# Dispatches without a wait per tile, and cosine attention with the first routing in two token halves

## Chip, cores and metric

One core of one Trainium2 chip. The metric is the device time of one launch in microseconds (us). The kernel before takes 2,576.53 us, the median of 3 runs (2,570.8 to 2,576.98).

## What is computed

Eight layers, each added to a stream `x` of 16 sequences x 256 tokens x 128 features (4,096 tokens, float32), each after a layer norm: cosine attention, a mixture of experts, a gated recurrence (GLRU), the same mixture of experts again, a Mamba-like layer, a channel mix, rotary attention, a channel mix. The two that matter here:

```python
# cosine attention: sequences are independent of each other
q, k, v = heads(norm(x) @ w_qkv)                  # 8 heads of 8 features
attn = softmax(8 * l2norm(q) @ l2norm(k).T, causal)
x = x + (attn @ v) @ w_out

# mixture of experts: 160 experts, each token goes to its best 8
probs = sigmoid(x @ router_w.T + expert_bias)
top_w, top_idx = top_k(probs, 8);  top_w = 2.5 * top_w / sum(top_w)
routed = sum over the 8 of top_w * (silu(x @ w_gate[e].T) @ w_down[e].T)
x = x + routed + silu(x @ w_gate_shared.T) @ w_down_shared.T
```

## The kernel before

`x` stays on chip as 32 tiles of 128 tokens; a step is 4 tiles (two sequences), and the mixture works in two halves of 16 tiles. For each half Vector and Tensor route the tokens and give each (token, expert) pair a row in a table in HBM. GpSimd then dispatches: for each tile, 8 indirect DMAs write its rows into `slot_rows`; before the next tile it waits until those of the last one have landed. The experts of a half run over the table (loads of `slot_rows` and of expert weights, three products, a store to `slot_results`) once its dispatch is through, and GpSimd gathers the results back by indirect DMA, which Vector sums into `x`. Cosine attention runs all 8 steps first, and a barrier of all engines ends it; then come both routings. GpSimd's program is in order: dispatch half 0, dispatch half 1, gather half 0, gather half 1, and the same for the second mixture, whose routings lie between and behind the GLRU steps.

Of the kernel before, what the change touches and what calls it, by code (L numbers as in the profile page):

```python
# [6 lines left out]
BF16 = mybir.dt.bfloat16  # L7
# [46 lines left out]
def program(nc, a):  # L54
    ctx = ExitStack()
    with ctx:
# [25 lines left out]
        both_eps = sb("both_eps", [P, 1])  # L82
        ones = sb("ones", [P, P])
# [4 lines left out]
        GLRU_AT = 17808  # L88
# [103 lines left out]
        Qs = view([P, 32, HROWS], BF16)  # L192
        Ks = view([P, 32, HROWS], BF16)
        QT = view([P, 2, 2, 4, SEQ], BF16)
        KT = view([P, 2, 2, 4, SEQ], BF16)
        VP = view([P, 2, TPI, 8, 32])
        PR = view([P, 2, 4, 384])
        REC = view([P, SEQ])
        OT = view([P, SEQ])
        a_link = signal("a_link", 6)  # L200
# [23 lines left out]
        def cos_vector(dve, layer):  # L224
            def front(s):
                front_stats(dve, s, layer)
                front_scale(dve, s, layer)
# [39 lines left out]
            def add(i):  # L267
                dve.wait_ge(a_y.sem, a_y.at(0, i))
                xs = X[:, bass.ds(i * TPI, TPI), :].rearrange("p t d -> p (t d)")
                dve.tensor_tensor(xs, psum[:, 0, :], xs, ALU.add).then_inc(a_x.sem, 1)  # L270

            def step(i, u, first=False, left=STEPS):

                if left >= 1:
                    normal(i + 1)
                if not first:
                    add(i - 1)
                if left >= 3:
                    front(i + 3)
                if left >= 1:  # L280
                    keys(i + 1, 1 - u)
                if left >= 2:
                    squares(i + 2)
                divide(i)

            front(0)
            squares(0)
            normal(0)
            front(1)
            keys(0, 0)  # L290
            squares(1)
            front(2)
            step(0, 0, first=True)
            step(1, 1)
            with dve.Fori(1, STEPS // 2 - 2) as i2:
                for u in range(2):
                    step(i2 * 2 + u, u)
            for i in range(STEPS - 4, STEPS):
                step(i, i % 2, left=STEPS - 1 - i)
            add(STEPS - 1)  # L300
            dve.wait_ge(a_x.sem, a_x.end(0))

# [14 lines left out]
        def cos_scalar(act, layer):  # L317
# [33 lines left out]
            def step(i, u, left=STEPS):  # L351
                weigh(i, 0)
                weigh(i, 1)
                if left >= 2:
                    tokens(i + 2)
                weigh(i, 2)
                if left >= 2:
                    projected(i + 2)
                if left >= 1:
                    rows(i + 1)  # L360
                weigh(i, 3)
                if left >= 1:
                    queries(i + 1, 1 - u)
                if left >= 2:
                    roots(i + 2)

            tokens(0)
            projected(0)
            roots(0)
            rows(0)  # L370
            queries(0, 0)
            tokens(1)
            projected(1)
            roots(1)
            with act.Fori(0, STEPS // 2 - 2) as i2:
                for u in range(2):
                    step(i2 * 2 + u, u)
            for i in range(STEPS - 4, STEPS):
                step(i, i % 2, left=STEPS - 1 - i)

        def cos_gpsimd(pool, layer):
            pool.memset(VP, 0.0).then_inc(constants, 1)
            pool.memset(Qs, 0.0).then_inc(constants, 1)
            pool.memset(Ks, 0.0).then_inc(constants, 1)
            pool.wait_ge(constants, 17)

            def norm(s):
                inverse_deviations(pool, s, layer, second=EPS)

            def values(s, u):  # L390

                pool.wait_ge(a_qkv.sem, a_qkv.at(0, s))
                pool.wait_ge(a_av.sem, a_av.before(0, s - 1))
                stand(pool)
                for n in range(4):
                    pool.tensor_copy(VP[:, u, :, n:8:4, DH * n:DH * n + DH],
                                     QKV[:, :, 128:192].rearrange("p t (h d) -> p t h d", d=DH)[:, :, n:8:4, :]).then_inc(a_vp.sem, 1)

            norm(0)
            values(0, 0)  # L400
            norm(1)
            values(1, 1)
            norm(2)
            with pool.Fori(0, STEPS // 2 - 2) as i2:
                for u in range(2):
                    norm(i2 * 2 + u + 3)
                    values(i2 * 2 + u + 2, u)
            norm(STEPS - 1)
            values(STEPS - 2, 0)
            values(STEPS - 1, 1)  # L410
# [44 lines left out]
        def cos_tensor(pe, layer):  # L455
            pe.wait_ge(constants, 17)
# [53 lines left out]
            def step(i, u, first=False, left=STEPS):  # L510
                scores(i, u, 0)
                scores(i, u, 1)
                if not first:
                    output(i - 1)
# [16 lines left out]
            front_tensor(pe, 0, layer)  # L531
            project(0)
            pe.wait_ge(a_qkv.sem, a_qkv.at(0, 0))
            transposes(0)
            front_tensor(pe, 1, layer)
            pe.wait_ge(a_qt.sem, a_qt.at(0, 0))
            pe.wait_ge(a_kt.sem, a_kt.at(0, 0))
            project(1)
            step(0, 0, first=True)
            step(1, 1)  # L540
            with pe.Fori(1, STEPS // 2 - 2) as i2:
                for u in range(2):
                    step(i2 * 2 + u, u)
            for i in range(STEPS - 4, STEPS):
                step(i, i % 2, left=STEPS - 1 - i)
            output(STEPS - 1)
# [1205 lines left out]
        OWN_END = view([P, NE])  # L1752
        OWN = view([P, NE])
# [4 lines left out]
        XNH = view([P, TILES, D])  # L1758
# [4 lines left out]
        EWB = view([P, UNROLL, GROUP, EW])  # L1763
# [4 lines left out]
        assert used[0] >= GLRU_AT + 7 * W  # L1768
        STAYS = view([P, STAYING, OWN_W])
# [4 lines left out]
        cleared = semaphore("cleared")  # L1774
        blocked = semaphore("blocked")
        stays = semaphore("stays")
# [245 lines left out]
        def dispatch(pool, run, h):  # L2022

            for t in range(HTILES * h, HTILES * h + HTILES):
                pool.wait_ge(e_xn.sem, e_xn.at(run, t // TPI))
                pool.wait_ge(s_idx.sem, s_idx.at(run, t // TPI))
                if t % HTILES:
                    pool.wait_ge(d_rows[h][(t - 1) % TPI].sem, d_rows[h][(t - 1) % TPI].at(run, (t - 1) % HTILES // TPI))
# [171 lines left out]
        def experts_tensor(pe, run, h):  # L2200
# [28 lines left out]
            def weights_in(g):  # L2229
                if GROUP_ORDER[g] in STAY:  # L2230
                    pe.wait_ge(stays, 16 * 4)
                    return
# [46 lines left out]
        def middle_vector(dve):  # L2279
# [3 lines left out]
            own_tiles(dve)  # L2283
            for h in range(HALVES):
                route_half(dve, 0, h, nothing)
# [52 lines left out]
        def middle_scalar(act):  # L2338

            for h in range(HALVES):  # L2340
                route_scalar(act, 0, h)
            for h in range(HALVES):
                experts_scalar(act, 0, h)
# [7 lines left out]
        def middle_gpsimd(pool):  # L2351

            pool.wait_ge(cleared, 16 * HALVES)
            for run in range(2):
                for h in range(HALVES):
                    dispatch(pool, run, h)
# [3 lines left out]
        def middle_tensor(pe):  # L2360
# [9 lines left out]
            pe.wait_ge(constants, 14)  # L2370
            for h in range(HALVES):
                route_tensor(pe, 0, h, nothing)
# [38 lines left out]
        def barriers(layers):  # L2411

            return sum(k not in ("moe", "glru") for k in LAYERS[:layers])

        def finish(eng, layer):

            eng.drain().then_inc(phase_done, 1)
            if layer == 0:
                eng.wait_ge(loaded_all, 16 * (len(weights) - FIRST_WEIGHTS))
# [5 lines left out]
        def _(sp):  # L2425
# [11 lines left out]
            sp.dma_start(block_of[:, 0:INTER], whole[:, 0:INTER]).then_inc(blocked, 16)  # L2437
            sp.dma_start(block_of[:, INTER:, 0:INTER], whole[:, INTER:, 0:INTER]).then_inc(blocked, 16)
            sp.dma_start(block_of[:, INTER:, INTER:], whole[:, 0:INTER, INTER:]).then_inc(blocked, 16)
            pair_of = a["expert_w"].rearrange("(n u p) c -> u p n c", u=2, p=P)  # L2440

# [4 lines left out]

            pairs_brought = slice(STAYING * GROUP // 2, NE // 2)
            own_parts(own_blocks.rearrange("p (n c) -> p n c", c=2 * D)[:, pairs_brought], pairs_brought, blocked)
            own_parts(STAYS.rearrange("p n (m c) -> p (n m) c", c=2 * D), slice(0, STAYING * GROUP // 2), stays)
            sp.wait_ge(constants, 14)  # L2450
            for h in range(2):
                sp.dma_start(slot_rows[h].rearrange("(p r) d -> p (r d)", p=P).rearrange("p (n z) -> p n z", z=512),
                             zeros[:].unsqueeze(1).broadcast_to([P, SLOT_TILES * D // 512, 512])).then_inc(cleared, 16)
            sp.wait_ge(blocked, 16 * 7)
# [9 lines left out]
        def _(dve):  # L2464
            begin(dve)
            cos_vector(dve, 0)
            finish(dve, 0)
# [11 lines left out]
        def _(act):  # L2479
            act.dma_start(X[:], a["x"].rearrange("(t p) d -> p t d", p=P)).then_inc(loaded, 16)  # L2480
            begin(act)
            cos_scalar(act, 0)
            finish(act, 0)
# [11 lines left out]
        def _(pool):  # L2495
# [8 lines left out]
            pool.memset(both_eps[:], EPS * RMS_EPS).then_inc(constants, 1)  # L2504
            pool.memset(ones[:], 1.0).then_inc(constants, 1)
# [5 lines left out]
            finish(pool, 0)  # L2511
# [10 lines left out]
        def _(pe):  # L2522
            begin(pe)
            cos_tensor(pe, 0)
            finish(pe, 0)
# [100 lines left out]
```

## Time and profile before

| | before |
|---|---|
| median of 3 runs | 2,576.53 us |
| the profiled execution | 2,582.02 us, span 2,580.2 us |
| busy: PE, DVE, ACT, POOL | 1,596.3 / 1,357.6 / 960.1 / 1,075.6 us |
| indirect writes of the dispatches (L2031) | x512, 509.1 us busy, 462.9 us idle before them |
| indirect reads of the gathers (L2042) | x512, 491.7 us busy, 204.0 us idle before them |
| last value products of cosine steps 4 to 8 (L448) begin at | 120.42, 140.97, 161.35, 181.74, 204.43 us |
| slots of half 0 complete, DVE begins to route half 1 | 317.59 us |
| slots of the first 4 tiles of half 1 | about 401 us |
| dispatch of half 0, half 1 (first run), issue | 288 to 485 us, 485 to 713 us |
| half 1's experts (first run) on PE | 717 to 888 us |
| dispatch of half 0, half 1 (second run), issue | 1,066 to 1,262 us, 1,262 to 1,493 us |
| experts of half 0 (second run) begin on PE | 1,268.66 us |
| starts of two indirect writes in a row, no wait between | 1.26 us apart |

PE is TensorE, DVE VectorE, ACT ScalarE, POOL GpSimd. The lower half gives starts and ends in us from the start of the span. An indirect DMA on POOL is the time in which GpSimd makes its descriptors; the transfer lands later. Idle time counts only where the engine is the one that others wait for.

### The profile page before, as it was taken

How to read it: one execution, taken by the hardware profiler on the slowest of the kernel's cores; microseconds unless marked ns; L12 is line 12 of the kernel's file. 1: busy time of each engine (PE TensorE's matmuls, PEld its weight loads, DVE VectorE, ACT ScalarE, POOL GpSimd, SP SyncE). 2: the span in 40 equal slices, each digit the busy share in tenths (PEclk: the TensorE clock that was granted, in tenths of full speed). 3: DMA queues.
4: the chain of work that ended last, by engine and by line, in shares of the span. 5: the costliest groups of instructions: out<-in, count | busy, mean ns of one | idle time of the engine just before them, and what ended most of it. 6: DMA issues, size and time to landing. Idle time of an engine off the chain costs nothing.

```text
span 2580.2 us, 40678 instructions
## 1 busy us (share of the span) xinstructions
PE 1596.3 (62%) x14020; PEld 1100.8 (43%) x14020; DVE 1357.6 (53%) x3644; ACT 960.1 (37%) x1757; POOL 1075.6 (42%) x1177
## 2 busy tenths in 40 slices
PE   3875250388378754455378368744255688888885
PEld 2554140256256544244256256522144334545453
DVE  3546881242135558668243135566346656776646
ACT  2662010133134441231134134337994234444434
POOL 2000366655577577666654577477403000000001
PEclk9897555688789875565589779975677669998997
DMA  7995111499599811211389589911100000000001
GB/s 227 236 390 206 44 43 43 139 304 342 194 310 357 283 53 50 65 42 43 121 292 356 207 267 351 328 52 49 32 1 1 1 1 1 2 1 1 1 2 33
DMA packets 276793, 352.97 MB, mean 137 GB/s; under 512 B 68624, under 2 KB 161104, under 8 KB 276432
## 3 DMA queue, kind: packets, MB, share of 16 engines
q10 hardware_dynamic: 83984, 153.13, 16.7%
q1 hardware_dynamic: 159840, 130.08, 16.6%
q0 software_dynamic: 32768, 67.17, 8.2%
q8 instruction: 114, 1.87, 0.3%
q14 instruction: 87, 0.71, 0.1%
HBM read 201.35 MB, written 167.51 MB: 143 GB/s over the span
## 4 chain that ended last, share of the span: by engine, by line
PE 29%; DVE 16%; POOL 14%; DMA 13%; issue 12%; ACT 12%; SPq 2%; ACTq 0%; POOLq 0%; DVEq 0%
POOL slot_rows L2031 14%; DMA slot_rows<-arena,SLOTS 7%; ACT arena L1144 5%; DMA arena<-expert_blocks 5%; PE psum L448 4%; PE psum L1595 2%; PE psum L2258 2%; PE psum L2248 2%; PE psum L1576 2%; DVE X L2010 2%; PE psum L432 2%; PE psum L2209 2%; PE psum L427 1%; ACT arena L1446 1%; SPq L2125 1%
## 5 line engine op out<-in xcount | busy, mean ns | idle before, releaser
L2031 POOL DMA_INDIRECT slot_rows<-arena,SLOTS x512 | 509.1, 994 | 462.9 <-issue 266.2
L2042 POOL DMA_INDIRECT arena<-slot_results,SLOTS x512 | 491.7, 960 | 204.0 <-issue 151.8
L1994 DVE COPY arena<-psum 128x512 f32<-128x512 f32 x288 | 196.9, 690 | 589.3 <-PE psum L2258 476.1
L2085 ACT ACTIVATE arena<-psum 128x512 f32<-128x512 f32 x288 | 172.0, 597 | 660.6 <-PE psum L2248 328.6
L2209 PE MATMUL psum<-ident,arena 128*128 128x128 f32 x1152 | 210.0, 311 | 229.9 <-DMA arena<-slot_rows 229.0
L169 POOL TENSOR_SCALAR rstd<-mv 128x4 f32<-128x4 f32 x32 | 6.8, 212 | 615.0 <-DVE mv L581 614.7
L2248 PE MATMUL psum<-arena 128*64 128x128 f32 x2304 | 207.2, 305 | 81.1 <-DMA arena<-expert_blocks 79.3
L2209 PEld LDWEIGHTS psum<-ident,arena 128*128 128x128 f32 x1152 | 135.7, 154 | 273.1 <-issue 129.2
L2258 PE MATMUL psum<-arena 64*128 64x128 f32 x2304 | 221.8, 315 | 23.0 <-DVE arena L1994 23.0
L2258 PEld LDWEIGHTS psum<-arena 64*128 64x128 f32 x2304 | 164.6, 202 | 76.8 <-issue 73.2
L2248 PEld LDWEIGHTS psum<-arena 128*64 128x64 f32 x2304 | 131.6, 147 | 139.7 <-DMA arena<-expert_blocks 94.2
L2010 DVE SCALAR_TENSOR_TENSOR X<-arena,WEIGHTS,X 128x128 f32<-128x128 f32 x512 | 179.9, 353 | 16.4 <-DMA arena<-slot_results,SLOTS 0.3
L1144 ACT ACTIVATE arena<-arena 128x1 f32<-128x1 f32 x510 | 150.0, 294 | 16.3
L1337 DVE TENSOR_REDUCE arena<-psum 128x1 f32<-128x128 f32 x256 | 74.2, 290 | 101.3 <-PE psum L1595 96.1
L606 PE MATMUL psum<-ident,XN 128*128 128x128 f32 x192 | 40.5, 349 | 140.7 <-DVE XN L594 121.5
L2092 ACT ACTIVATE arena<-psum 128x256 f32<-128x256 f32 x288 | 110.3, 383 | 43.1 <-PE psum L2258 30.7
L1446 ACT ACTIVATE arena<-psum 128x1536 f32<-128x1536 f32 x64 | 92.8, 1449 | 79.9 <-PE psum L432 79.9
L1338 DVE TENSOR_REDUCE arena<-psum 128x1 f32<-128x256 f32 x256 | 106.1, 414 | 0.0
L448 PE MATMUL psum<-arena 128*32 128x256 f32 (+1 forms) x1536 | 96.1, 358 | 8.6 <-ACT arena L1446 5.3
L606 PEld LDWEIGHTS psum<-ident,XN 128*128 128x128 f32 x192 | 28.5, 179 | 154.2 <-issue 80.3
L448 PE MATMUL psum<-arena,ones 128*32 128x256 f32 (+1 forms) x1536 | 91.3, 343 | 0.0
L427 PE MATMUL psum<-arena 51*128 51x256 bf16 (+1 forms) x384 | 65.0, 286 | 40.1 <-ACT arena L349 22.5
(253 smaller groups left out, 3051.3 us busy)
## 6 DMA issues: line engine op xcount, KB each, us to landing
arena<-slot_rows ACTq DMA_DIRECT2D x288, 256.0 KB
slot_results<-arena ACTq DMA_DIRECT2D x288, 256.0 KB
arena<-expert_blocks SPq DMA_DIRECT2D x512, 96.0 KB
slot_rows<-zeros SPq DMA_DIRECT2D x2, 18432.0 KB, 80.6
arena<-own_blocks SPq DMA_DIRECT2D x44, 256.0 KB, 6.2
slot_rows<-arena,SLOTS POOLq DMA_INDIRECT x512, 2.2
arena<-slot_results,SLOTS POOLq DMA_INDIRECT x512
expert_blocks<-in_expert_w SPq DMA_DIRECT2D x1, 7680.0 KB, 26.9
```

The lines of the kernel that those rows point to most:

```text
L448: mm = pe.matmul(psum[32 * r:32 * r + 32, 3, 256 * half + lo:256 * half + hi], ones4[:, head_of(n, r) % 4, :] if half else vp(kt, head_of( ...
L1144: act.activation(H[:, g, t:t + 1], U[:, g, t:t + 1], ACT.Tanh, bias=H[:, g, t - 1:t]).then_inc(m_h[g], 1)
L1446: act.activation(PR2[:, g % 2], psum[:, 4:8, 0:384], ACT.Exp, scale=DH ** -0.5).then_inc(r_exp.sem, 1)
L1994: dve.tensor_copy(YSB[:, p].rearrange("p (c h) d -> p h c d", h=2), psum[:, first:first + 2, 0:256].rearrange("p h (c d) -> p h c d", c=2) ...
L2010: dve.scalar_tensor_tensor(X[:, t, :], GATHERED[:, j, k], WEIGHTS[:, t, k:k + 1], X[:, t, :], ALU.mult, ALU.add).then_inc(g_sum.sem, 1)
L2031: pool.indirect_dma_start(out=slot_rows[h], out_offset=bass.IndirectOffsetOnAxis(ap=slots_of(t, k), axis=0), in_=XNH[:, t], in_offset=None ...
L2042: pool.indirect_dma_start(out=GATHERED[:, n % TPI, k], out_offset=None, in_=slot_results[h], in_offset=bass.IndirectOffsetOnAxis(ap=slots_ ...
L2085: act.activation(XSBT[:, g % 2], psum[:, g % 2, :], ACT.Copy).then_inc(c_xt.sem, 1)
L2092: act.activation(HEB[:, g % 2], psum[:, 2 + 5 * (g % 2), 0:256], ACT.Silu).then_inc(c_he.sem, 1)
L2209: mm = pe.transpose(psum[:, p % 2, P * q:P * q + P], XSB[:, p, q], ident[:])
L2248: mm = pe.matmul(psum[lo:lo + INTER, 2 + 5 * (p % 2), o:o + P], gate_of(g, q), XSBT[:, p % 2, P * q:P * q + P], start=True, stop=True, ski ...
L2258: mm = pe.matmul(psum[:, 3 + 2 * (p % 2) + q % 2, c:c + P], HEB[lo:lo + INTER, p % 2, c:c + P], down_of(g, q), start=True, stop=True, skip ...
```

## The change

- A dispatch no longer waits for the previous tile's DMAs; what reads `slot_rows` waits for all of them, as before.
- `cos_vector`, `cos_scalar` and `cos_tensor` take a range of steps, with loops unrolled and a pipeline fill of their own. Order: cosine steps 0 to 3, routing and slots of half 0, cosine steps 4 to 7, routing and slots of half 1. The barrier behind the cosine layer is gone, so GpSimd can dispatch half 0 beside the second four steps.
- GpSimd does nothing in the cosine steps any more: the padded copy of V goes to Vector (`padded`), the inverse deviation to Scalar (`deviations`, a square root) and Vector (`invert`, a reciprocal).
- Views in the arena move so that both layers' buffers live side by side; each half of `slot_rows` is cleared with a semaphore of its own, half 0 ahead of the copies of the expert weights.

```diff
-        GLRU_AT = 17808
+        GLRU_AT = 10320
...
-        def cos_vector(dve, layer):
-            def front(s):
+        def cos_vector(dve, layer, begin, end):
+            def stats_of(s):
                 front_stats(dve, s, layer)
+
+            def scale(s):
+                invert(dve, s, layer)
                 front_scale(dve, s, layer)
...
+            def padded(s):
+
+                dve.wait_ge(a_qkv.sem, a_qkv.at(0, s))
+                dve.wait_ge(a_av.sem, a_av.before(0, s - 1))
+                for n in range(4):
+                    dve.tensor_copy(VP[:, s % 2, :, n:8:4, DH * n:DH * n + DH],
+                                    QKV[:, :, 128:192].rearrange("p t (h d) -> p t h d", d=DH)[:, :, n:8:4, :]).then_inc(a_vp.sem, 1)
...
+            for i in range(begin, end):
+                step(i)
+            add(end - 1)
+            dve.wait_ge(a_x.sem, a_x.at(0, end - 1))
...
-        def cos_scalar(act, layer):
+        def cos_scalar(act, layer, begin, end):
+            def spread(s):
+                deviations(act, s, layer, first_eps[:, 0:1], EPS)
...
-            def norm(s):
-                inverse_deviations(pool, s, layer, second=EPS)
...
             for t in range(HTILES * h, HTILES * h + HTILES):
                 pool.wait_ge(e_xn.sem, e_xn.at(run, t // TPI))
                 pool.wait_ge(s_idx.sem, s_idx.at(run, t // TPI))
-                if t % HTILES:
-                    pool.wait_ge(d_rows[h][(t - 1) % TPI].sem, d_rows[h][(t - 1) % TPI].at(run, (t - 1) % HTILES // TPI))
                 stand(pool)
...
-            own_tiles(dve)
             for h in range(HALVES):
+                cos_vector(dve, 0, HSTEPS * h, HSTEPS * h + HSTEPS)
+                if h == 0:
+                    own_tiles(dve)
+                dve.wait_ge(loaded_all, 16 * (len(weights) - FIRST_WEIGHTS))
                 route_half(dve, 0, h, nothing)
                 slots(dve, 0, h)
...
             for h in range(HALVES):
+                cos_scalar(act, 0, HSTEPS * h, HSTEPS * h + HSTEPS)
                 route_scalar(act, 0, h)
...
-            pool.wait_ge(cleared, 16 * HALVES)
             for run in range(2):
                 for h in range(HALVES):
+                    pool.wait_ge(cleared[h], 16)
                     dispatch(pool, run, h)
...
             for h in range(HALVES):
+                cos_tensor(pe, 0, HSTEPS * h, HSTEPS * h + HSTEPS)
+                pe.wait_ge(loaded_all, 16 * (len(weights) - FIRST_WEIGHTS))
                 route_tensor(pe, 0, h, nothing)
                 count(pe, 0, h)
...
+            sp.wait_ge(constants, CONSTANTS)
+            clear(0)
+            sp.dma_start(block_of[:, 0:INTER], whole[:, 0:INTER]).then_inc(blocked, 16)
+            sp.dma_start(block_of[:, INTER:, 0:INTER], whole[:, INTER:, 0:INTER]).then_inc(blocked, 16)
+            sp.dma_start(block_of[:, INTER:, INTER:], whole[:, 0:INTER, INTER:]).then_inc(blocked, 16)
...
+            clear(1)
```

## Rows read from the trace of the kernel before

**Rows 1.** Waits of POOL: engine, line, waited for, us in total, times, longest.
```profile
POOL slot_rows L2031 <- DMA slot_rows<-arena,SLOTS: 194.3, 58, 6.3
```
**Rows 2.** Chain (first row) and timelines of POOL and PE, first run: start, us.
```profile
211.50 3.11 DVE arena L1827 x16
...
288.25 1.22 POOL L2031 DMA_INDIRECT slot_rows<-arena,SLOTS  x1 [111.89 <-issue]
...
490.01 2.96 PE L2209 MATMUL psum<-ident,arena 128*128 128x128 f32 x12 [88.34 <-DMA arena<-slot_rows]
...
669.64 0.72 PE L2258 MATMUL psum<-arena 64*128 64x128 f32 x8 [0.44 <-DVE arena L1994]
```
**Rows 3.** Timeline of POOL, and the chain in the second run.
```profile
892.88 1.00 POOL L2042 DMA_INDIRECT arena<-slot_results,SLOTS  x1 [19.43 <-DMA slot_results<-arena]
...
1495.53 4.21 DMA arena<-slot_rows
1672.64 13.89 issue
```

More of the change, by code:

```diff
@@ L82, in program @@
         both_eps = sb("both_eps", [P, 1])
+        first_eps = sb("first_eps", [P, 1])
+        CONSTANTS = 15
         ones = sb("ones", [P, P])
@@ L191, in program @@
         HML = view([P, 64, 3, DH], BF16)
-        Qs = view([P, 32, HROWS], BF16)
-        Ks = view([P, 32, HROWS], BF16)
         QT = view([P, 2, 2, 4, SEQ], BF16)
         KT = view([P, 2, 2, 4, SEQ], BF16)
-        VP = view([P, 2, TPI, 8, 32])
         PR = view([P, 2, 4, 384])
@@ L199, in program @@
         OT = view([P, SEQ])
+        assert used[0] <= GLRU_AT + 7 * W
+        used[0] = GATHER_AT
+        Qs = view([P, 32, HROWS], BF16)
+        Ks = view([P, 32, HROWS], BF16)
+        VP = view([P, 2, TPI, 8, 32])
         a_link = signal("a_link", 6)
@@ L268, in add, with step @@
                 dve.wait_ge(a_y.sem, a_y.at(0, i))
-                xs = X[:, bass.ds(i * TPI, TPI), :].rearrange("p t d -> p (t d)")
+                xs = X[:, i * TPI:i * TPI + TPI, :].rearrange("p t d -> p (t d)")
                 dve.tensor_tensor(xs, psum[:, 0, :], xs, ALU.add).then_inc(a_x.sem, 1)
-            def step(i, u, first=False, left=STEPS):
+            def padded(s):
[4 more added lines that the diff above has]
+                                    QKV[:, :, 128:192].rearrange("p t (h d) -> p t h d", d=DH)[:, :, n:8:4, :]).then_inc(a_vp.sem, 1)
+            def step(i):
+                left = end - 1 - i
                 if left >= 1:
                     normal(i + 1)
-                if not first:
+                if left >= 2:
+                    scale(i + 2)
+                if i > begin:
                     add(i - 1)
                 if left >= 3:
-                    front(i + 3)
+                    stats_of(i + 3)
                 if left >= 1:
-                    keys(i + 1, 1 - u)
+                    keys(i + 1, (i + 1) % 2)
                 if left >= 2:
@@ L284, in step @@
                 divide(i)
[L286 to L301, printed above, removed]
+                if left >= 2:
+                    padded(i + 2)
+            dve.wait_ge(constants, CONSTANTS + 3)
+            stats_of(begin)
+            scale(begin)
+            stats_of(begin + 1)
+            squares(begin)
+            padded(begin)
+            normal(begin)
+            scale(begin + 1)
+            stats_of(begin + 2)
+            keys(begin, begin % 2)
+            squares(begin + 1)
+            padded(begin + 1)
+            for i in range(begin, end):
+                step(i)
+            add(end - 1)
+            dve.wait_ge(a_x.sem, a_x.at(0, end - 1))
         def psum_b16(bank):
@@ L349, in weigh, with step @@
                 act.activation(PR[:, n % 2], psum[:, 4:8, 0:384], ACT.Exp, scale=8.0).then_inc(a_exp.sem, 1)
-            def step(i, u, left=STEPS):
+            def step(i):
+                left = end - 1 - i
                 weigh(i, 0)
@@ L362, in step @@
                 if left >= 1:
-                    queries(i + 1, 1 - u)
+                    queries(i + 1, (i + 1) % 2)
                 if left >= 2:
                     roots(i + 2)
[L367 to L379, printed above, removed]
+                if left >= 3:
+                    spread(i + 3)
+            act.wait_ge(constants, CONSTANTS + 3)
+            spread(begin)
+            tokens(begin)
+            projected(begin)
+            roots(begin)
+            spread(begin + 1)
+            rows(begin)
+            queries(begin, begin % 2)
+            tokens(begin + 1)
+            projected(begin + 1)
+            roots(begin + 1)
+            spread(begin + 2)
+            for i in range(begin, end):
+                step(i)
         def cos_gpsimd(pool, layer):
@@ L384, in cos_gpsimd @@
             pool.memset(Ks, 0.0).then_inc(constants, 1)
-            pool.wait_ge(constants, 17)
-            def norm(s):
-                inverse_deviations(pool, s, layer, second=EPS)
[L390 to L410, printed above, removed]
         def rows_of(x, u, k):
@@ L453, in weigh_values, with cos_tensor @@
             return mm
-        def cos_tensor(pe, layer):
-            pe.wait_ge(constants, 17)
+        def cos_tensor(pe, layer, begin, end):
+            pe.wait_ge(constants, CONSTANTS + 3)
             def project(s):
@@ L508, in output, with step @@
                 mm.then_inc(a_y.sem, 1)
-            def step(i, u, first=False, left=STEPS):
+            def step(i):
+                u, left = i % 2, end - 1 - i
                 scores(i, u, 0)
                 scores(i, u, 1)
-                if not first:
+                if i > begin:
                     output(i - 1)
@@ L529, in step @@
                 values(i, u, 3)
[L531 to L546, printed above, removed]
+            front_tensor(pe, begin, layer)
+            project(begin)
+            pe.wait_ge(a_qkv.sem, a_qkv.at(0, begin))
+            transposes(begin)
+            front_tensor(pe, begin + 1, layer)
+            pe.wait_ge(a_qt.sem, a_qt.at(0, begin))
+            pe.wait_ge(a_kt.sem, a_kt.at(0, begin))
+            project(begin + 1)
+            for i in range(begin, end):
+                step(i)
+            output(end - 1)
         def earlier(layer):
@@ L1751, in program @@
         INCL = view([P, NE])
-        OWN_END = view([P, NE])
-        OWN = view([P, NE])
         DELTA = view([P, NE])
@@ L1757, in program @@
         JUNK2 = view([P, GROUP, NE], BF16)
-        XNH = view([P, TILES, D])
         EXT = view([P, W])
@@ L1762, in program @@
         RSTD = view([P, HTILES])
-        EWB = view([P, UNROLL, GROUP, EW])
         assert used[0] == GLRU_AT
@@ L1768, in program @@
         assert used[0] >= GLRU_AT + 7 * W
+        EWB = view([P, UNROLL, GROUP, EW])
+        OWN_END = view([P, NE])
+        OWN = view([P, NE])
+        XNH = view([P, TILES, D])
         STAYS = view([P, STAYING, OWN_W])
@@ L1773, in program @@
         GATHERED = view([P, TPI, TOPK, D])
-        cleared = semaphore("cleared")
+        cleared = [semaphore(f"cleared{h}") for h in range(HALVES)]
         blocked = semaphore("blocked")
-        stays = semaphore("stays")
         e_stat = signal("e_stat", HTILES, HALVES)
@@ L2230, in weights_in @@
                 if GROUP_ORDER[g] in STAY:
-                    pe.wait_ge(stays, 16 * 4)
+                    pe.wait_ge(blocked, 16 * 11)
                     return
@@ L2340, in middle_scalar @@
             for h in range(HALVES):
+                cos_scalar(act, 0, HSTEPS * h, HSTEPS * h + HSTEPS)
                 route_scalar(act, 0, h)
+            act.wait_ge(loaded_all, 16 * (len(weights) - FIRST_WEIGHTS))
             for h in range(HALVES):
@@ L2368, in experts @@
                 pe.wait_ge(c_ysb.sem, c_ysb.end(HALVES * run + 1))
-            pe.wait_ge(constants, 14)
+            pe.wait_ge(constants, CONSTANTS)
             for h in range(HALVES):
+                cos_tensor(pe, 0, HSTEPS * h, HSTEPS * h + HSTEPS)
+                pe.wait_ge(loaded_all, 16 * (len(weights) - FIRST_WEIGHTS))
                 route_tensor(pe, 0, h, nothing)
@@ L2411, in barriers @@
         def barriers(layers):
-            return sum(k not in ("moe", "glru") for k in LAYERS[:layers])
+            return sum(k not in ("cos", "moe", "glru") for k in LAYERS[:layers])
         def finish(eng, layer):
             eng.drain().then_inc(phase_done, 1)
-            if layer == 0:
-                eng.wait_ge(loaded_all, 16 * (len(weights) - FIRST_WEIGHTS))
             eng.wait_ge(phase_done, ENGINES * barriers(layer + 1))
@@ L2436, in _, with clear @@
             block_of = expert_blocks.rearrange("(e p) c -> e p c", p=P)
-            sp.dma_start(block_of[:, 0:INTER], whole[:, 0:INTER]).then_inc(blocked, 16)
-            sp.dma_start(block_of[:, INTER:, 0:INTER], whole[:, INTER:, 0:INTER]).then_inc(blocked, 16)
-            sp.dma_start(block_of[:, INTER:, INTER:], whole[:, 0:INTER, INTER:]).then_inc(blocked, 16)
             pair_of = a["expert_w"].rearrange("(n u p) c -> u p n c", u=2, p=P)
+            def clear(h):
+                sp.dma_start(slot_rows[h].rearrange("(p r) d -> p (r d)", p=P).rearrange("p (n z) -> p n z", z=512),
+                             zeros[:].unsqueeze(1).broadcast_to([P, SLOT_TILES * D // 512, 512])).then_inc(cleared[h], 16)
             def own_parts(rows, pairs, done):
@@ L2445, in own_parts @@
                     sp.dma_start(rows[INTER * u:INTER * (u + 1), :, 2 * INTER:], pair_of[u, 0:INTER, pairs, INTER:]).then_inc(done, 16)
+            sp.wait_ge(constants, CONSTANTS)
[3 more added lines that the diff above has]
+            sp.dma_start(block_of[:, INTER:, INTER:], whole[:, 0:INTER, INTER:]).then_inc(blocked, 16)
             pairs_brought = slice(STAYING * GROUP // 2, NE // 2)
             own_parts(own_blocks.rearrange("p (n c) -> p n c", c=2 * D)[:, pairs_brought], pairs_brought, blocked)
[L2449 to L2454, printed above, removed]
+            own_parts(STAYS.rearrange("p n (m c) -> p (n m) c", c=2 * D), slice(0, STAYING * GROUP // 2), blocked)
+            clear(1)
+            sp.wait_ge(blocked, 16 * 11)
             for run in range(2):
@@ L2465, in _ @@
             begin(dve)
-            cos_vector(dve, 0)
-            finish(dve, 0)
             middle_vector(dve)
@@ L2481, in _ @@
             begin(act)
-            cos_scalar(act, 0)
-            finish(act, 0)
             middle_scalar(act)
@@ L2504, in _ @@
             pool.memset(both_eps[:], EPS * RMS_EPS).then_inc(constants, 1)
+            pool.memset(first_eps[:], EPS * EPS).then_inc(constants, 1)
             pool.memset(ones[:], 1.0).then_inc(constants, 1)
@@ L2510, in _ @@
             cos_gpsimd(pool, 0)
-            finish(pool, 0)
             middle_gpsimd(pool)
@@ L2523, in _ @@
             begin(pe)
-            cos_tensor(pe, 0)
-            finish(pe, 0)
             middle_tensor(pe)
```

## The prediction, made before the change was run

> What bounds the stretch is a chain of stages in which the dispatches count twice. GpSimd issues the 512 indirect writes of the dispatches and waits 194.3 us in all for the last tile to land [rows 1]. The first dispatch begins at 288.25 us, the experts of half 0 at 490.01 us, when it is through; they are finished at about 670 us [rows 2]. The second dispatch, slowed by the same waits, holds the experts of half 1 until 717 us, and the second gather begins at 892.88 us. In the second run the second dispatch ends so late that half 1 gets its first rows at 1495.53 us, and the stage ends at 1672.64 us [rows 3].
>
> The change, first run. Eight cosine steps end at 211.50 us, and 76.7 us of routing stand before the first dispatch [rows 2]. By the table a step takes 20.6 us, so four end near 129 us; first dispatch at about 205 us. An issue without the wait takes 1.26 us, a tile 10.1 us: this dispatch ends near 370 us. Vector and Tensor finish half 0's slots near 235 us, need about 110 us for the other four cosine steps with their new fill (estimate: 113 us from 16 to 129), and 84 us for the second routing. So the half 0 experts start near 437 us, held by the routing and no longer by GpSimd: 53 us earlier. Their 182 us grow to about 189 by the denser indirect writes; the second dispatch, 430 to 600 us, is done before them, and half 1 follows without the 45 us gap: 626 to 798 us instead of 717 to 888. That is 90 us.
>
> Second run: the dispatch starts at 976 us, takes 167 instead of 196 us, and the routing of half 1 is ready just then, so half 0 starts at 1149 us. With the second dispatch (231 us before) down to 170, it hides behind the experts: half 1 from 1336 to 1510 us instead of 1498 to 1672. In all 162 us come off: 2,415 us, and a little for longer cosine steps on Vector and Scalar.
>
> It would end slower if unwaited indirect writes clogged the DMA engines so that each of the four expert stages took 45 us more and the second cosine half stood on the path: then about 2,600 us.
>
> Predicted 2,420 us, 2,390 to 2,465; faster 0.96, within 0.3% 0.02, slower 0.02.

## The result, and the profile after

The changed kernel takes 2,392.12 us (median of 4 runs, 2,391.33 to 2,401.65) against 2,576.7 us for the kernel before beside it: a ratio of 0.930, 95% interval 0.927 to 0.932. The profiled execution has a span of 2,390.7 us (before 2,580.2), so the trace has 189.5 us to account for (184.6 by the medians: the profiled execution of the kernel before was 5 us above its median).

The waits of POOL in the changed kernel; columns as in [rows 1]. L2025 is the indirect write of the dispatch (L2031 before), L2036 the indirect read of the gather (L2042 before):

```profile
POOL slot_rows L2025 <- issue: 333.7, 509, 178.8
POOL arena L2036 <- issue: 152.1, 494, 1.9
POOL arena L2036 <- DMA slot_results<-arena: 87.8, 4, 26.9
POOL slot_rows L2025 <- DVE SLOTS L1981: 48.1, 2, 39.8
```

The row of [rows 1], 194.3 us for landing rows, has no counterpart. Two others came: GpSimd now waits for slots (48.1 us in all, 39.8 of them ahead of the second dispatch), and its waits for the experts' last stores went from 2 with 42.8 us to 4 with 87.8 us. The longest "issue" row, 178.8 us, is the idle time ahead of the first dispatch.

Timelines of the changed kernel, POOL and then PE, at the places that answer to [rows 2] and [rows 3]: start, duration, operation, in brackets the idle time before and what ended it.

```profile
201.08 1.22 POOL L2025 DMA_INDIRECT slot_rows<-arena,SLOTS  x1 [178.77 <-issue]
...
408.58 0.96 POOL L2025 DMA_INDIRECT slot_rows<-arena,SLOTS  x1 [39.81 <-DVE SLOTS L1981]
...
601.01 0.98 POOL L2036 DMA_INDIRECT arena<-slot_results,SLOTS  x1 [26.91 <-DMA slot_results<-arena]
...
781.41 1.00 POOL L2036 DMA_INDIRECT arena<-slot_results,SLOTS  x1 [20.14 <-DMA slot_results<-arena]
...
955.16 1.00 POOL L2025 DMA_INDIRECT slot_rows<-arena,SLOTS  x1 [8.34 <-DVE SLOTS L1981]
```
```profile
417.71 0.66 PE L2203 MATMUL psum<-ident,arena 128*128 128x128 f32 x2 [0.60 <-issue]
...
601.01 0.90 PE L2203 MATMUL psum<-ident,arena 128*128 128x128 f32 x3 [6.25 <-DMA arena<-slot_rows]
...
1127.06 1.30 PE L2203 MATMUL psum<-ident,arena 128*128 128x128 f32 x5 [2.84 <-DMA arena<-slot_rows]
...
1311.84 0.91 PE L2203 MATMUL psum<-ident,arena 128*128 128x128 f32 x3 [6.31 <-DMA arena<-slot_rows]
```

Each PE row is the first product of one half's experts. Before, the same four began at 490.01 ([rows 2]), 717.14, 1,268.66 and 1,497.4 us:

```profile
717.14 2.98 PE L2209 MATMUL psum<-ident,arena 128*128 128x128 f32 x12 [46.79 <-DMA arena<-slot_rows]
...
1268.66 1.94 PE L2209 MATMUL psum<-ident,arena 128*128 128x128 f32 x8 [30.41 <-DMA arena<-slot_rows]
...
1497.40 1.97 PE L2209 MATMUL psum<-ident,arena 128*128 128x128 f32 x8 [49.25 <-DMA arena<-slot_rows]
```

Each stood behind a long wait for dispatched rows (88.3, 46.8, 30.4 and 49.3 us). Now none does: the first begins 0.6 us after the last placing product of PE, and the other three wait 2.8 to 6.3 us. The second gather starts at 781.41 instead of 892.88 us (111.5 us earlier), the second run's first dispatch at 955.16 instead of 1,066.02 us (110.9), and the chain of the changed kernel reaches the stage's end at 1,484.40 instead of 1,672.64 us (188.2):

```profile
1475.19 4.14 DMA arena<-expert_blocks
1484.40 13.73 issue
1499.90 5.47 PE psum L1194 x8
```

So the first run gives 111 us, the second another 77 us, and what follows takes as long as before (907.6 us before, 906.3 after, span minus the stage's end).

Busy time in stretches of the changed kernel, in the order PE, PEld, DVE, ACT, POOL, then PE clock, DMA share, GB/s. The stretches are the first four cosine steps, slots and placing of half 0, the second four cosine steps, and the four expert stages:

```profile
16.00:123.00 107.00, 67.45 (x905) 46.58 (x905) 49.47 (x137) 54.77 (x63) 5.29 (x3) 0.89 0.97 327
201.00:232.00 31.00, 4.48 (x20) 1.30 (x20) 24.61 (x64) 0.13 (x1) 24.76 (x21) 0.50 1.05 403
232.00:332.00 100.00, 68.33 (x911) 47.42 (x912) 48.39 (x127) 54.65 (x63) 75.98 (x79) 0.84 0.17 54
418.00:597.00 179.00, 147.51 (x1440) 108.85 (x1438) 69.09 (x117) 71.65 (x145) 119.49 (x121) 0.90 0.96 329
601.00:778.00 177.00, 146.85 (x1440) 107.49 (x1440) 91.15 (x200) 70.37 (x144) 121.54 (x128) 0.91 0.99 338
1127.00:1307.00 180.00, 148.89 (x1440) 109.77 (x1440) 69.15 (x117) 71.29 (x145) 123.55 (x125) 0.89 0.96 331
1312.00:1484.00 172.00, 142.12 (x1440) 104.14 (x1440) 91.35 (x200) 69.96 (x144) 121.01 (x128) 0.94 1.00 348
```

The third line is the overlap that the split makes: 76 us of GpSimd's descriptor making beside a PE that is busy for 68 of 100 us. The last four lines are the expert stages, which themselves hardly changed: from the start of PE's first to that of its last products 176.3, 175.9, 177.8 and 171.1 us, before 179.6, 171.3, 178.8 and 173.8 us, at a DMA share of 0.96 to 1.00 now and 0.93 to 1.00 before. The time came from starting them sooner.

### The profile page after: what moved, and what is told of

The parts are those of the page before. It is cut to its first block, busy times and chain, and to the rows that moved or that the text cites. A ratio compares the mean times of both kernels' runs of the same rounds, so it can differ in the third digit from the quotient of the medians.

```text
span 2390.7 us, 40537 instructions
## 1 busy us (share of the span) xinstructions
PE 1590.1 (67%) x14020; PEld 1098.1 (46%) x14020; DVE 1362.6 (57%) x3684; ACT 958.3 (40%) x1762; POOL 1060.8 (44%) x1130
## 4 chain that ended last, share of the span: by engine, by line
PE 37%; DVE 21%; ACT 14%; DMA 12%; issue 8%; SPq 4%; POOL 2%; ACTq 0%; DVEq 0%; POOLq 0%
DMA arena<-expert_blocks 10%; ACT arena L1141 6%; PE psum L2252 4%; PE psum L449 4%; PE psum L2242 4%; PE psum L2203 3%; PE psum L1592 2%; SPq L2119 2%; PE psum L1573 2%; DVE X L2006 2%; PE psum L433 2%; POOL slot_rows L2025 2%; PE psum L428 2%; ACT arena L1443 1%; PE psum L1589 1%
## 5 line engine op out<-in xcount | busy, mean ns | idle before, releaser
L2025 POOL DMA_INDIRECT slot_rows<-arena,SLOTS x512 | 511.2, 998 | 382.1 <-issue 333.7
L2036 POOL DMA_INDIRECT arena<-slot_results,SLOTS x512 | 491.3, 959 | 248.1 <-issue 152.1
L2203 PE MATMUL psum<-ident,arena 128*128 128x128 f32 x1152 | 208.9, 310 | 30.4 <-DMA arena<-slot_rows 29.1
L2006 DVE SCALAR_TENSOR_TENSOR X<-arena,WEIGHTS,X 128x128 f32<-128x128 f32 x512 | 179.6, 352 | 19.6 <-DMA arena<-slot_results,SLOTS 3.7
```

The costliest lines, as they stand in the source:

```text
L2006: dve.scalar_tensor_tensor(X[:, t, :], GATHERED[:, j, k], WEIGHTS[:, t, k:k + 1], X[:, t, :], ALU.mult, ALU.add).then_inc(g_sum.sem, 1)
L2025: pool.indirect_dma_start(out=slot_rows[h], out_offset=bass.IndirectOffsetOnAxis(ap=slots_of(t, k), axis=0), in_=XNH[:, t], in_offset=None ...
L2036: pool.indirect_dma_start(out=GATHERED[:, n % TPI, k], out_offset=None, in_=slot_results[h], in_offset=bass.IndirectOffsetOnAxis(ap=slots_ ...
L2203: mm = pe.transpose(psum[:, p % 2, P * q:P * q + P], XSB[:, p, q], ident[:])
```

## Experiments

The four ran on one chip with the kernel before (median 2,585.65 us there). Ratios are to the kernel before; the changed kernel has 0.930, measured beside a median of 2,576.7 us, so times of the two groups are comparable only to some 10 us. Spans are of the profiled executions; for the kernel before and the changed kernel they are those given above.

### The waits alone: the kernel before, its dispatch without the wait

```diff
                 pool.wait_ge(s_idx.sem, s_idx.at(run, t // TPI))
-                if t % HTILES:
-                    pool.wait_ge(d_rows[h][(t - 1) % TPI].sem, d_rows[h][(t - 1) % TPI].at(run, (t - 1) % HTILES // TPI))
```

> The kernel before with the wait for the previous tile's rows taken out of the dispatch, nothing else. Theory (the wait lies on the path through the dispatch of half 1, twice): first run, dispatch of half 0 from 288 to 451 us, half 0's experts from about 457 to 637 us, dispatch of half 1 done by 614, half 1's experts 640 to 815 instead of 717 to 888 us, so the second gather about 75 us earlier; second run another 77 us, as the changed kernel shows (529 us from its first dispatch to the stage's end, 606 before). About 2,425 us, 151 us off, which leaves 33 us to the two token halves. Rival (the two halves bring the larger part, because the first dispatch starts 87 us earlier): no more than 97 us off, 2,480 us or above.

Measured: 2,440.59 us, ratio 0.946 (0.942 to 0.949), span 2,438.7 us, 141.5 us under the span before. The PE timeline of this run:

```profile
459.63 0.66 PE L2207 MATMUL psum<-ident,arena 128*128 128x128 f32 x2 [59.71 <-DMA arena<-slot_rows]
...
645.72 1.11 PE L2207 MATMUL psum<-ident,arena 128*128 128x128 f32 x4 [6.41 <-DMA arena<-slot_rows]
```

Half 0's experts start 30.4 us earlier than in [rows 2], half 1's 71.4 us. The gather's row below puts the first run's gain at 67.7 us (892.88 minus 825.17); from there to the second run's last gather it takes 709.6 us (1,534.75 minus 825.17) instead of 784.7. The rival (most of the gain from the two halves) allowed at most 97 us: the waits alone bring most of the gain. The forecast was 10 us too good in its spans, half of it because half 1's experts began at 645.7 and not at 640 us.

```profile
825.17 1.01 POOL L2040 DMA_INDIRECT arena<-slot_results,SLOTS  x1 [18.91 <-DMA slot_results<-arena]
```

### The two halves alone: the changed kernel with all waits

```diff
                 pool.wait_ge(s_idx.sem, s_idx.at(run, t // TPI))
+                if t % HTILES:
+                    pool.wait_ge(d_rows[h][(t - 1) % TPI].sem, d_rows[h][(t - 1) % TPI].at(run, (t - 1) % HTILES // TPI))
```

> The changed kernel with the wait per tile put back in all four dispatches: the two token halves alone. Theory: dispatch of half 0 from 201 to about 400 us, still ahead of half 1's slots at 408 us; dispatch of half 1 from 408 to about 640 us, half 1's experts start at about 643 instead of 601 us, the stage ends near 816 instead of 778 us; second run 77 us longer. About 2,507 us, 115 us above the changed kernel. Rival (most of the gain is the halves): 2,430 us or less. If both parts simply added up (151 of the waits from 184 in all), 2,543 us.

Measured: 2,510.44 us, ratio 0.971 (0.968 to 0.975), span 2,511.9 us. Waits of POOL and timeline of PE:

```profile
POOL slot_rows L2027 <- DMA slot_rows<-arena,SLOTS: 204.4, 59, 7.6
```
```profile
418.97 0.66 PE L2205 MATMUL psum<-ident,arena 128*128 128x128 f32 x2 [0.58 <-issue]
...
643.52 0.69 PE L2205 MATMUL psum<-ident,arena 128*128 128x128 f32 x2 [41.76 <-DMA arena<-slot_rows]
```

Half 0's experts start as early as in the changed kernel, and half 1's then stand 41.8 us for the second dispatch, 42.5 us later than in the changed kernel (643.52 against 601.01). The second run, from its first dispatch to its last gather, takes 614.6 us (1,608.91 minus 994.35) against 534.0 in the changed kernel. As expected to 4 us. The two parts alone take 141.5 and 68.3 us off the span, 209.8 together, and the change 189.5: they overlap by 20 us. By the medians (145.1 and 75.2 against 184.6) it is 36 us, so the size is rough. In the traces it lies in the first run: at its second gather the parts alone are 67.7 and 72.9 us (892.88 minus 819.99) ahead of the kernel before, and together 111.5, 29 us less than their sum.

### The wait in the first dispatch alone

```diff
+                if t % HTILES and run == 0 and h == 0:
+                    pool.wait_ge(d_rows[h][(t - 1) % TPI].sem, d_rows[h][(t - 1) % TPI].at(run, (t - 1) % HTILES // TPI))
```

> The changed kernel with the wait put back in the very first dispatch alone (first run, half 0). Theory: that dispatch then ends at about 400 us, still ahead of the slots of half 1 (408 us), so nothing moves: 2,392 us, at most 4 us more. Rival (each wait costs its own length wherever it stands): 15 times 2.13 us more, 2,424 us.

Measured: 2,396.61 us, ratio 0.928 (0.925 to 0.932), the same as the changed kernel within the intervals. Waits and timeline of POOL:

```profile
POOL slot_rows L2027 <- DMA slot_rows<-arena,SLOTS: 36.0, 14, 5.5
```
```profile
405.93 2.13 POOL L2027 DMA_INDIRECT slot_rows<-arena,SLOTS  x1 [0.30 <-issue]
411.24 0.95 POOL L2027 DMA_INDIRECT slot_rows<-arena,SLOTS  x1 [3.19 <-DVE SLOTS L1981]
```

36 us of waiting are back and cost nothing that can be measured, for what follows needs the slots of half 1, which come at this time anyway (GpSimd waits the last 3.2 of its 39.8 us). The dispatch ended at 408 us and not at 400, so this slack is used up to the last few microseconds. This is the overlap of the two parts: without the halves this same wait cost 30.4 us of the start of the experts.

### The halves without the overlap

```diff
                     pool.wait_ge(cleared[h], 16)
+                    if run == 0 and h == 0:
+                        pool.wait_ge(a_x.sem, a_x.at(0, STEPS - 1))
```

> The changed kernel, but GpSimd starts the first dispatch only when the second half's cosine steps are over, at about 330 us; barrier, GpSimd's relief and all else stay as in the changed kernel. Theory (of the split only the overlap of GpSimd's dispatch with the second cosine half is worth something): dispatch of half 0 from 331 to 493 us, its experts from about 498 instead of 418 us, the stage ends near 855 instead of 778 us: about 2,470 us. Rival (the gain of the split comes from the removed barrier and from the work taken off GpSimd): 2,392 to 2,400 us.

Measured: 2,483.5 us, ratio 0.961 (0.958 to 0.965). Timelines of POOL and PE:

```profile
336.32 1.22 POOL L2025 DMA_INDIRECT slot_rows<-arena,SLOTS  x1 [314.24 <-DVE X L277]
```
```profile
504.28 0.87 PE L2203 MATMUL psum<-ident,arena 128*128 128x128 f32 x3 [84.91 <-DMA arena<-slot_rows]
...
693.86 0.90 PE L2203 MATMUL psum<-ident,arena 128*128 128x128 f32 x3 [6.75 <-DMA arena<-slot_rows]
```

Half 1's experts start 92.9 us later than in the changed kernel: without the overlap nothing of the split's gain is left. The cost was set 13 us too low (first dispatch at 336 and not 331 us, and 190 us from half 0's experts to half 1's, where the changed kernel takes 183; the trace is of an execution 12 us above the median, so part of these 12 us may be its own). This kernel is also slower than the waits alone (2,440.59 us): with the overlap taken out the first dispatch starts at 336.32 instead of 286.60 us. Of these 50 us about 20 are the second pipeline fill (the eight cosine steps take some 230 us instead of 208). The other 30 are the slots of half 0's remaining tiles: there they are made beside the dispatch (285.6 to 316.0 us), here before it. So the split itself costs about 20 us, with the missing barrier and GpSimd's relief already in them; neither of the two was measured alone.

## Why the prediction was right, and where its steps were off

The prediction was 2,420 us (2,390 to 2,465), faster; measured were 2,392.12 us, near the lower end.

**The main cause: dispatches that hold the experts.** The forecast was that GpSimd's two dispatches per mixture, issued in order, set when each half's experts may start, and that the wait per tile made them last too long. That held: the kernel became faster above all because GpSimd no longer waits for each tile's rows to land, so its dispatches end sooner and the experts start sooner. The kernel before with only the wait taken out took 2,440.59 us, a ratio of 0.946: three quarters of the change's gain (141.5 of 189.5 us of span). In that trace half 1's experts of the first run start at 645.7 instead of 717.1 us. Put back into the changed kernel, all these waits made the span 121.2 us longer. The two token halves with the waits kept gave 0.971 (2,510.44 us); the two parts overlap, as the next paragraph explains.

**What a wait is worth is decided by what stands behind it.** The waits add up to 194.3 us in the kernel before, and removing them gave 141.5 us. With the wait put back in the first dispatch of the changed kernel alone, GpSimd waited 36.0 us more, and the time was 2,396.61 us, ratio 0.928 against 0.930, no difference. In the kernel before, where GpSimd starts to dispatch only after all eight cosine steps, the same waits did count: taking the waits out let half 0's experts start 30.4 us earlier. The prediction had this step right: half 0's experts in the first run are "held by the routing and no longer by GpSimd". In the changed kernel PE starts them 0.6 us after its last placing product, while the dispatch's last write had been issued at 368 us.

**The overlap.** The forecast was a first dispatch at about 205 us beside the second four cosine steps. It began at 201.08 us. With GpSimd held until the second cosine half was over, and all else as in the changed kernel, the time rose to 2,483.5 us, above the 2,440.59 us of the kernel before with only its waits taken out. So that overlap brings the split's gain. The missing barrier and the work taken off GpSimd, which this kernel kept, bring nothing that pays for the second pipeline fill: its eight cosine steps took some 20 us longer than unsplit. Neither was measured alone.

**Where the numbers were off: the start of half 0's experts, set at 437 us and measured at 417.7.** This is the term that was mis-sized, by 19 us of the 26 us by which the stage's end in all came earlier than forecast (188 us off instead of 162). Three parts of it: the first four cosine steps were over at about 125 us and not 129, so the slots of half 0 were done at 230.5 us and not at 235; the second four cosine steps took 103 us, to 333 us, and not 110, an estimate made from the 129; and the second routing was taken as 84 us to the slots of its first four tiles, with 7 us more to the experts. That last was a misreading of the trace of before, which has these slots at 392.07 us, 74.5 us after the routing began at 317.59; the 401 us given for them are the end of the last tile's placing on PE, after which PE is free for the experts. So the 84 us already reached to the experts, and the 7 us were counted twice. The changed kernel repeats both lengths: from 333.1 us it takes 75 us to the first slots and 84.7 to the experts.

```profile
317.59 3.19 DVE L1827 BATCH_NORM_STATS2 arena<-X 128x6 f32<-128x128 f32 x16
...
392.07 0.19 DVE L1985 TENSOR_TENSOR SLOTS<-SLOT,IN_TILE 128x32 int32<-128x32 int32 x1
```
```profile
333.06 3.19 DVE L1823 BATCH_NORM_STATS2 arena<-X 128x6 f32<-128x128 f32 x16
...
407.51 0.19 DVE L1981 TENSOR_TENSOR SLOTS<-SLOT,IN_TILE 128x32 int32<-128x32 int32 x1
```

The first pair of rows is the kernel before, the second the changed one: the routing of half 1 begins, and its first slots are made. The forecast also added some 5 us for longer cosine steps on Vector and Scalar, which did not come. With the 26 us this puts the result near the range's lower end: the main mechanism was right, and the width of the range took up the errors of size.

**The expert stages.** The prediction made the experts of half 0 in each run 7 us longer for denser indirect writes. Nothing of the sort came: from the first to the last products on TensorE they took 176 and 178 us, against 180 and 179 before, with the second dispatch now over before the stage ends, in the first run at 574 us (GpSimd busy 119.5 us in the stage instead of 97.1 us). So from half 0's first product to half 1's the first run took 183 us, 6 less than forecast. Half 1's stage of the first run took 176 us against 171, which took 5 us back. The Trainium skill, "DMA: Bandwidth & Descriptors", section "Issuing engines are not separate DMA queues", says that transfers started by the Scalar, Sync or GpSimd engine all run on the same 16 DMA engines and interleave. The trace agrees as far as it goes: the DMA share of these stages was already 0.93 to 1.00 before and is 0.96 to 1.00 after.

**The second run.** A forecast of 534 us from its first dispatch to the stage's end, measured 529.2 (before 606.6): the dispatch of half 0 took 167.7 us (167 forecast, 198 before, where the forecast had read 196), and the second one hid behind half 0's experts, as forecast.

**The way to the other side** was clogged DMA engines with 45 us more in each expert stage. No stage grew by more than 5 us.

## What to carry to other kernels

When one engine issues transfers for two halves in order, ask for each wait which consumer it delays: here, once the dispatch of half 0 ran beside the second cosine half, its waits were free (36 us for nothing), while those of the next dispatch held half 1's experts back by 42 us. A wait between DMAs that write different rows can go if the reader waits for all of them. Splitting a stage in two halves costs a second pipeline fill (about 17 us here: 227 us for the eight cosine steps instead of 210), and in this kernel it paid because another engine's long job ran beside the second half; with that job held back, the time was 43 us above the kernel before with only its waits taken out. Put that job's start, not the barrier, at the centre of the plan.

## What the runs showed of the hardware

- Clearing and copying weights at a DMA share of 1.05 (403 GB/s, 201 to 232 us) ran beside the first tiles' dispatch without stopping GpSimd: 21 indirect writes in 31 us, 0.30 us between two as in quiet stretches; the few that took longer are those of the next point.
- Some indirect writes take GpSimd longer: the median is 0.96 us, the longest 2.13 us. In the changed kernel those at 213.24, 215.03 and 216.75 us took 1.49, 1.42 and 1.26 us, just beside three DVE operations that read two tiles in SBUF at 213.07, 213.93 and 214.79 us (128 x 640 float32, 0.82 us each), a scan behind them and a fourth such operation at 217.29 us. The Trainium skill, "GPSIMD Engine Reference", section "Key points", says that GpSimd shares its SBUF interfaces with VectorE and contends with DVE instructions that have two SBUF inputs. The trace agrees in where the long ones lie: of the 46 writes above 1.05 us 45 overlap a DVE operation with two SBUF inputs, and of the other 466 only 71 do. No run here took the operations away. The sum is small: 512 writes took 511.2 us, and at 0.96 us each they would take 492.
- Four cosine steps without GpSimd's share of the work took about as long as with it: the fourth step's last value products begin at 119.12 us, and at 120.42 us before. The comparison is rough, for in the changed kernel no fifth step runs beside the fourth.

```profile
213.07 0.82 DVE L1955 TENSOR_TENSOR arena<-arena 128x640 f32<-128x640 f32 x1
213.93 0.83 DVE L1957 TENSOR_TENSOR arena<-arena 128x640 f32<-128x640 f32 x1
214.79 0.83 DVE L1959 TENSOR_TENSOR arena<-arena 128x640 f32<-128x640 f32 x1
```
```profile
213.24 1.49 POOL L2025 DMA_INDIRECT slot_rows<-arena,SLOTS  x1 [0.31 <-issue]
215.03 1.42 POOL L2025 DMA_INDIRECT slot_rows<-arena,SLOTS  x1 [0.30 <-issue]
216.75 1.26 POOL L2025 DMA_INDIRECT slot_rows<-arena,SLOTS  x1 [0.30 <-issue]
```
